# First graph layer of a four-layer GNN: edges visited in an order of their source, with one-hot matmuls in place of the scatter-add

### Which function is being tuned?

```python
# x (12500, 64); src, dst (400000,), sorted by dst
def _L0_gnn_ref(node_emb, edge_index, W1, b1, W2, b2, Wg, bg):
    src, dst = (edge_index[0], edge_index[1])
    pair_emb = jnp.concatenate([node_emb[src], node_emb[dst]], axis=-1)
    h = jax.nn.relu(pair_emb @ W1 + b1)
    interaction = h @ W2 + b2
    gate = jax.nn.sigmoid(interaction @ Wg + bg)
    gated = interaction * gate
    summed = jax.ops.segment_sum(gated, src, num_segments=N)
    counts = jax.ops.segment_sum(jnp.ones((src.shape[0],)), src, num_segments=N)
    return summed / jnp.maximum(counts, 1.0)[:, None]
...
x = _layernorm(x + _L0_gnn_ref(x, edge_index, ...))
x = _layernorm(x + _L1_gnn_ref(x, ..., src, dst))   # attention, summed by dst
x = _layernorm(x + _L2_gnn_ref(x, edge_index, ...)) # two GAT convolutions, summed by dst
x = _layernorm(x + _L3_gnn_ref(x, src, dst, ...))   # relational, summed by dst
```

### What was edited?

Ahead of the edge loop the kernel now sorts the edges into blocks of sources. Source `s` belongs to block `s % 98` with place `s // 98` in it. A first pass over the 125 chunks makes one-hot rows of each tile's blocks on VectorE and counts them on TensorE. A short stage on the counts works out where each block begins, rounded up to whole tiles of 128 edges. A second pass computes each edge's rank in its chunk and block by matmuls, places the edge's code (`dst * 256 + src // 98 + 1`) into a small 128 x 48 tile by a one-hot matmul, and three indirect DMAs per chunk add these, 16 codes per row, to one of three DRAM tables. The new edge loop has 135 steps of 24 tiles, in 6 groups of four. All edges of a tile have one block, so the source part is a one-hot matmul (three bf16 parts) with that block's 128 x 64 rows in SBUF, and the sum by source is a one-hot matmul added by VectorE to the block's rows in SBUF. Both read the block's number from SBUF into registers. The one gather per tile is now for `dst`. Ahead of the loop, the table of first rows is no longer scattered for this layer, and after it the five tables are no longer loaded.

The diff, cut to its core (the removed loop is shown above):

```diff
 NSMP = L // T
 GRP = 4
-GROUPS = [(g, min(GRP, T - g)) for g in range(0, T, GRP)]
-NG = len(GROUPS)
-ACCS = 5
+SW = 48
+GS = 16
+SG = SW // GS
+BK = 256
+FIVE = 5
+TS = 24
...
             tab = sb(c, "tab0", [P, K, 2 * D])
             node_block("pair", proj={
                 "of": (x_sb, w_pair[:, 0:2 * D], bias_pair[:, :], 2 * D, tab, 0),
-                "stores": [(tabB_d, D, 2 * D), (tabA_d, 0, D)],
-                "scatter": (firstrows_d, lambda k: tab[:, k, D:2 * D]), "head": (head0, tabB_d)})
-
+                "stores": [(tabB_d, D, 2 * D)]})
+            with phase() as c1:
+                block = c1.enter_context(nc.Block())
+
+                @block.vector
+                def _(dve):
+                    step = Steps(dve, sem("order_keep"))
+                    step(dve.tensor_copy(edge_sums[:, :, 0:D], tab[:, :, 0:D]))
...
+                    def _(pe):
+                        def body(j, r, n):
+                            hold(pe, s_hot, j + 1)
+                            if since(j, RING):
+                                hold(pe, s_cc, j - (RING - 1))
+                            for t in range(T):
+                                last = pe.matmul(bank[r][0:K, t:t + 1], lhsT=hot[r][:, t, :], rhs=onesb[:, 0:1],
+                                                 start=True, stop=True)
+                            last.then_inc(s_cnt, 1)
+                        chunk_loop(pe, body)
...
+                        def body(j, r, n):
+                            if since(j, RING):
+                                dve.wait_ge(s_cnt, j - (RING - 1))
+                            dve.tensor_tensor(hot[r][:, :, :], bc(iota_ps[:, 0:K], 1, [P, T, K]),
+                                              bc(blk_of[:, bass.ds(j * T, T)], 2, [P, T, K]),
+                                              ALU.is_equal).then_inc(s_hot, 1)
+                        chunk_loop(dve, body)
...
+                def _(pool):
+                    def moves(r, n, j):
+                        hold(pool, s_row, j + 1)
+                        hold(pool, s_to, j + 1)
+                        hold(pool, sorted_landed[r], n * (16 * SG) + 16)
+                        for i in range(SG):
+                            pool.indirect_dma_start(
+                                out=sorted_d[r], out_offset=bass.IndirectOffsetOnAxis(ap=target[r][:, i:i + 1], axis=0),
+                                in_=rows[r][:, i * GS:(i + 1) * GS], in_offset=None, compute_op=ALU.add)\
+                                .then_inc(sorted_landed[r], 16)
...
+                    def place_rows(j, r):
+                        hold(pe, s_put, j + 1)
+                        if since(j, 2):
+                            hold(pe, s_row, j - 1)
+                        for t in range(T):
+                            last = pe.matmul(bank[2 + r][:, 0:SW], lhsT=row_hot[r][:, t, :], rhs=col_val[r][:, t, :],
+                                             start=(t == 0), stop=(t == T - 1))
+                        last.then_inc(s_out, 1)
+
+                    def body(j, r, n):
+                        hold(pe, s_hot, j + 1)
+                        for g in range(NF):
+                            if g >= 2 or since(j, 1):
+                                hold(pe, s_ext, j * NF + (g - 1))
+                            ps = bank[g % 2]
+                            pe.matmul(ps[:, 0:FIVE * K], lhsT=aboveb[:, :],
+                                      rhs=hot[r][:, g * FIVE:(g + 1) * FIVE, :].rearrange("p t k -> p (t k)"),
+                                      start=True, stop=False)
+                            for u in range(FIVE):
+                                t = g * FIVE + u
+                                last = pe.matmul(ps[:, u * K:(u + 1) * K],
+                                                 lhsT=rows_of[:, t:t + 1].to_broadcast([D, P]),
+                                                 rhs=rank_rows[:, bass.ds(j, 1), :].rearrange("p c k -> p (c k)"),
+                                                 start=False, stop=(u == FIVE - 1))
+                            last.then_inc(s_rk, 1)
...
+                        for i in range(SG):
+                            last = pe.matmul(target_ps[:, i:i + 1], lhsT=by_row[:, i, :],
+                                             rhs=move_by[:, bass.ds(j, 1)], start=True, stop=True)
+                        last.then_inc(s_tg, 1)
+                        if since(j, 1):
+                            place_rows(j - 1, (r - 1) % RING)
+                    chunk_loop(pe, body)
+                    place_rows(CH - 1, (CH - 1) % RING)
...
+                    def take(j, r, n):
+                        act.wait_ge(s_out, j + 1)
+                        if since(j, RING):
+                            act.wait_ge(sorted_landed[r], n * (16 * SG) + 16)
+                        act.activation(rows[r][:, :], bank[2 + r][:, 0:SW], ACT.Copy).then_inc(s_row, 1)
...
+                    def mark(j, r):
+                        dve.tensor_tensor(hot[r][:, :, :], bc(iota_ps[:, 0:K], 1, [P, T, K]),
+                                          bc(blk_of[:, bass.ds(j * T, T)], 2, [P, T, K]), ALU.is_equal)\
+                            .then_inc(s_hot, 1)
+                    mark(0, 0)
+
+                    def body(j, r, n):
+                        step.chunk(j, 2 * NF + 4)
+                        if since(j, RING):
+                            dve.wait_ge(s_tg, j - (RING - 1))
+                        dve.tensor_scalar(begun[r][:, :], group_f[:, :], first_group[:, bass.ds(j, 1)], None,
+                                          ALU.is_ge).then_inc(s_beg, 1)
+                        for g in range(NF):
+                            dve.wait_ge(s_rk, j * NF + (g + 1))
+                            ps = bank[g % 2][:, 0:FIVE * K].rearrange("p (t k) -> p t k", k=K)
+                            dve.wait_ge(s_hot, j + 1)
+                            step(dve.tensor_tensor(picked[:, :, :], ps, hot[r][:, g * FIVE:(g + 1) * FIVE, :], ALU.mult))
+                            dve.sem_inc(s_ext, 1)
+                            step(dve.tensor_reduce(place[:, g * FIVE:(g + 1) * FIVE], picked[:, :, :], AX, ALU.add))
+                        mark(j + 1, (r + 1) % RING)
+                        step(floor_div(dve, to_row[:, :], place[:, :], SW))
+                        step(dve.scalar_tensor_tensor(to_col[:, :], to_row[:, :], -float(SW), place[:, :],
+                                                      ALU.mult, ALU.add))
+                        if since(j, RING):
+                            dve.wait_ge(s_out, j - (RING - 1))
+                        step(dve.tensor_tensor(col_val[r][:, :, :], bc(iota_ps[:, 0:SW], 1, [P, T, SW]),
+                                               bc(to_col[:, :], 2, [P, T, SW]), ALU.is_equal))
+                        dve.wait_ge(s_val, j + 1)
+                        step(dve.tensor_tensor(row_hot[r][:, :, :], bc(iota_ps, 1, [P, T, P]),
+                                               bc(to_row[:, :], 2, [P, T, P]), ALU.is_equal))
+                        dve.tensor_tensor(col_val[r][:, :, :], col_val[r][:, :, :],
+                                          bc(values_ps, 2, [P, T, SW]), ALU.mult).then_inc(s_put, 1)
+                        dve.wait_ge(s_tg, j + 1)
+                        if since(j, RING):
+                            dve.wait_ge(sorted_landed[r], n * (16 * SG) + 16)
+                        dve.tensor_tensor(target[r][:, :], target_ps, own_group[:, :], ALU.add).then_inc(s_to, 1)
+                        step.end_chunk()
+                    chunk_loop(dve, body)
+
...
+            def blocks_of(engine, j, g):
+
+                return nc.values_load_multi_w_load_instructions(
+                    k_row[0:1, bass.ds(j * TS + g * GRP, GRP)], engines=(ENGINES[engine],),
+                    min_val=0, max_val=K - 1)[1]
+
...
                 def body(j, r, n):
...
+                    if since(j, RING):
+                        sp.wait_ge(s_idx, j - (RING - 1))
+                    for a in range(RING):
+                        sp.dma_start(V[r][a][:, :], values_v[a][bass.ds(j * TS, TS), :]).then_inc(s_v[r], 16)
+                tile_loop(sp, body)
...
             def _(pool):
...
+                pool.iota(next_i[:, :], [[0, 1]], base=1, channel_multiplier=1).then_inc(s_io, 1)
 
                 def body(j, r, n):
...
+                    hold(pool, s_idx, j + 1)
+                    if since(j, RING):
+                        hold(pool, s_h, j * NG - (RING - 1) * NG)
+                    for t in range(TS):
+                        pool.indirect_dma_start(
+                            out=G[r][:, t, :], out_offset=None, in_=tabB_d,
+                            in_offset=bass.IndirectOffsetOnAxis(ap=idx[r][:, t:t + 1], axis=0)).then_inc(s_g[r], 16)
+                tile_loop(pool, body)
...
+                def spread(j, r, g):
+                    hold(pe, s_vs, j + 1)
+                    if g or since(j, 1):
```

(205 more changed lines are left out.)

511 lines of the change are left out of this document (335 added, 176 removed).

### What did one profiled run look like?

The page is one execution under the profiler, slowest core; times in us unless marked ns, Lnnn a source line. Parts: engine busy times, 40 slices in busy tenths (PEclk is TensorE's granted clock), DMA queues, the critical chain, the costliest instruction groups (busy, mean ns, idle before and its releaser), DMA issues. The chain is left out here.

```text
span 30664.0 us, 129659 instructions
## 1 busy us (share of the span) xinstructions
PE 5553.8 (18%) x27451; PEld 4198.2 (14%) x27451; DVE 9430.6 (31%) x11795; ACT 5106.8 (17%) x6160; POOL 22867.9 (75%) x20106
## 2 busy tenths in 40 slices
PE   1444444444444430000000000000000006000000
PEld 1333333333333320000000000000000003000000
DVE  1222222222222235555542222222222224222223
ACT  0111111111111112222211111111111113111111
POOL 4888888888888877777767777777777772777775
PEclk9666666666666655555555555555555558555555
DMA  5222222222222233333322222211222216111111
GB/s 200 30 29 29 30 29 29 29 29 29 29 29 29 29 66 98 96 96 96 95 63 50 49 49 49 49 42 46 49 49 49 49 45 280 49 48 48 48 48 36
DMA packets 1294489, 1780.95 MB, mean 58 GB/s; under 512 B 896726, under 2 KB 911886, under 8 KB 1275846
## 3 DMA queue, kind: packets, MB, share of 16 engines
q0 software_dynamic: 982496, 773.35, 17.6%
q1 hardware_dynamic: 230885, 476.02, 4.7%
q10 hardware_dynamic: 81025, 530.68, 4.3%
HBM read 890.75 MB, written 887.95 MB: 58 GB/s over the span
## 5 line engine op out<-in xcount | busy, mean ns | idle before, releaser
L668 POOL DMA_INDIRECT acc_d<-sums,idxs x3125 | 5143.9, 1646 | 952.1 <-issue 869.9
L661 POOL DMA_INDIRECT G<-tabA_d,idx x3125 | 3481.2, 1114 | 1009.3 <-issue 953.0
L905 POOL DMA_INDIRECT e_G<-y_d,e_idx x3125 | 3281.6, 1050 | 1102.2 <-issue 1065.2
L905 POOL DMA_INDIRECT c2e_G<-tabH_d,c2e_idx x3125 | 3297.4, 1055 | 1073.9 <-issue 1055.3
L905 POOL DMA_INDIRECT c1e_G<-tabH_d,c1e_idx x3125 | 3294.9, 1054 | 1076.4 <-issue 1057.8
L905 POOL DMA_INDIRECT e_G<-tabG_d,e_idx x3125 | 3273.6, 1048 | 1089.2 <-issue 1074.4
L731 PE MATMUL psum<-ident,H 128*64 128x128 f32 x3125 | 680.1, 352 | 5640.9 <-DVE H L785 5640.9
L785 DVE TENSOR_TENSOR H<-G,F 128x1600 f32<-128x1600 f32 x125 | 376.1, 3009 | 4125.8 <-DMA G<-tabA_d,idx 4125.7
L1048 PE MATMUL psum<-ident,fin_c 128*128 128x128 f32 x4 | 1.5, 487 | 8811.3 <-issue 8811.3
L1048 PE MATMUL psum<-ident,fin 128*128 128x128 f32 x4 | 1.5, 486 | 8783.1 <-PEq L145 4407.8
L702 ACT ACTIVATE HT<-psum 64x512 f32<-64x512 f32 x875 | 475.1, 543 | 5385.1 <-PE psum L731 5351.9
(11 more groups left out here) (415 smaller groups left out, 17117.7 us busy)
## 6 DMA issues: line engine op xcount, KB each, us to landing
state_d<-e_rows ACTq DMA_DIRECT2D x250, 825.0 KB
y_d<-yb SPq DMA_DIRECT2D x98, 2048.0 KB
state_d<-c1e_rows ACTq DMA_DIRECT2D x125, 825.0 KB
state_d<-c2e_rows ACTq DMA_DIRECT2D x125, 825.0 KB
firstrows_d<-zeros ACTq DMA_DIRECT2D x32, 3125.0 KB
Br<-firstrows_d SPq DMA_DIRECT2D x125, 800.0 KB
e_Br<-firstrows_d SPq DMA_DIRECT2D x125, 800.0 KB
G<-tabA_d,idx POOLq DMA_INDIRECT x3125
```

Of the source, the lines that this page charges most:

```text
L661: pool.indirect_dma_start(out=G[r][:, t, :], out_offset=None, in_=tabA_d, in_offset=bass.IndirectOffsetOnAxis(ap=idx[r][:, t:t + 1], axis= ...
L668: pool.indirect_dma_start(out=acc_d[t % ACCS], out_offset=bass.IndirectOffsetOnAxis(ap=idxs[r][:, t:t + 1], axis=0), in_=sums[r][:, t, :], ...
L905: pool.indirect_dma_start(out=G[r][:, t, :], out_offset=None, in_=table, in_offset=bass.IndirectOffsetOnAxis(ap=idx[r][:, t:t + 1], axis=0))\
```

### How fast was the old version?

| | |
|---|---|
| median of 3 runs | 30653.7 us (30637.94 to 30669.11) |
| the profiled execution's own time | 30665.7 us |
| its span | 30664.0 us |
| GpSimd (POOL) busy | 22867.9 us, 75% |
| VectorE (DVE) busy | 9430.6 us, 31% |
| TensorE (PE) busy | 5553.8 us, 18% |
| TensorE weight loads (PEld) busy | 4198.2 us, 14% |
| ScalarE (ACT) busy | 5106.8 us, 17% |
| DMA queues of GpSimd | 982496 packets, 773.35 MB |
| in 3000 to 6000 us: POOL, PE, DVE, ACT busy | 2456.65, 1341.08, 866.11, 464.04 us |
| in 3000 to 6000 us: granted clock of TensorE | 0.61 |

### What was expected?

GpSimd bounded the old loop; the new one was a chain of waiting engines at 7.0 us per group. 30654 - 10587 - 182 + 5670 + 2375 + 440 + 250 = 28620 us; forecast 28600, range 27500 to 30000.

### Faster or slower?

New time over old: 1.0885, so slower.

The changed kernel takes 33371.94 us (median of 8 runs, 33363.58 to 33375.23), the kernel before 30659.02 us beside it. The ratio is 1.0885, with a 95% interval of 1.0873 to 1.0897: it is slower by 2713 us, where 28600 us was forecast.

A forecast was written before the change was run, and what follows sets the result against it.

The forecast's parts named there:

- 1.40 us per gather: New edge loop: GpSimd's cost of one gather per tile, at least 4530 us for 135 x 24 gathers.
- 5.6 us per group of four tiles: New edge loop: GpSimd's gather time per group, below the 7.0 us estimated for the whole group.
- The strongest way to the slow side: New loop: TensorE's lower clock, serial hand-overs and register reads make groups 10.5 us, kernel about 31450 us; slower, chance 0.06.
- 7.0 us per group: New edge loop: estimated time of a four-tile group passing through waiting engines, 5670 us for 810 groups.
- interaction and combination at 1.16 and 1.00 us: New loop's groups: times of these two parts at the higher clock; the interaction 2.07 us at the lower.
- the loop's forecast of 5670 us: New edge loop: 810 groups at an estimated 7.0 us each, added back in the sum.
- The old loop's removal: Replaced edge loop: GpSimd's gathers, scatters and idle time fill the whole stage, so 10587 us go.
- The counting, block starts, sort and splitting: Ahead of the loop: sort 2375 us, counting 440 us, prefix sums, block starts and splitting 250 us.
- the sort is VectorE's: Sort ahead of the loop: VectorE sets its time, some 19 us per chunk, 2375 us for 125 chunks.
- the limit of the loop: New edge loop: doubted that GpSimd, at 5.6 us of gathers per group, stays the limit; a group takes 7.0 us.
- the 182 us for the scatter of first rows: One of the two scatters of first rows goes, half of 195.0 + 169.5, saving 182 us.

### Why was the prediction wrong?

The forecast was 28600 us, faster; the kernel takes 33372 us, slower by 2713 us.

**The main cause: an unbroken burst of 24 gathers stops the loop on TensorE until it is over.** The new loop is issued so that GpSimd gets a step's 24 indices at once and sends 24 indirect gathers in a row, 30 us. TensorE's results in that time reach the engines that wait for them up to 24 us late, and one of the six groups of each step takes 31.6 us in place of 8.5. A step takes 78.8 us; with the gathers left out it took 55.7 us, and with the same gathers sent four after each group 55.9 us. That is 22.9 us x 135 steps = 3.1 ms. With the gathers paced, and nothing else altered, the kernel took 30326 us against 33372 us, which turns the change from 8.9% slower into 1.1% faster.

**The step that failed: a gather was priced by GpSimd's time alone.** The prediction took 1.40 us per gather, 5.6 us per group of four tiles, and set it beside the other engines' work as if it cost them nothing as long as GpSimd was not the limit. GpSimd's price was even too high, 0.95 + 0.30 us. What was missing is what the burst does to TensorE. The old loop did not show it: there GpSimd sent gathers and scatter-adds in turn, 0.3 us between them, and TensorE's groups went on in 3.7 to 8.3 us beside that. But the profile before does show it in the last layer's final stage, where GpSimd sends 98 gathers in a row from 30350.49 us on. A matmul, a weight load and a matmul of that stretch, one of the gathers, and 16 of the same matmuls after its end:

```profile
30411.50 0.26 PE L404 MATMUL psum<-w_res,l3p_xT 64*128 64x64 f32 x1 [2.54 <-issue]
30411.77 0.94 POOL L1500 DMA_INDIRECT S<-state_d,last_i  x1 [0.30 <-issue]
30412.90 0.28 PEld L404 LDWEIGHTS psum<-w_res,l3p_xT 64*128 64x128 f32 x1 [2.52 <-issue]
...
30414.30 0.26 PE L404 MATMUL psum<-w_res,l3p_xT 64*128 64x64 f32 x1 [2.54 <-issue]
...
30493.78 3.67 PE L404 MATMUL psum<-w_res,l3p_xT 64*128 64x64 f32 x16
```

Beside the gathers TensorE starts one weight load or matmul every 1.40 us and waits for no other engine that the profile shows; after their end 16 such matmuls take 3.67 us. The strongest way to the slow side was named as a group of 10.5 us from hand-overs and register reads, so the direction was thought of, the mechanism was not.

**A term that was too small: 7.0 us per group.** The groups outside the burst take 9.3 us on average (55.9 / 6), 1.9 ms more over 810 groups. The sum took interaction and combination at 1.16 and 1.00 us, times of the higher clock. In the new loop the granted clock is 0.50 throughout. The combination takes 1.97 us there, which is 0.97 of the 2.3 us; the interaction, whose matmuls now start two at a time in the trace, takes 1.23. The rest is a chain in which each engine waits for the next: in a group of 8.9 us the source part takes 1.62 us, the bias 0.58, interaction and combination 3.2, then 0.9 us pass until VectorE's four additions begin, in which it reads the block numbers, then 1.3 us for the additions and 0.75 for the next comparison, which the next source part waits for. This term alone would not have made the kernel slower: with the gathers paced it is in the 30326 us. But those lie 1.7 ms above the forecast and above its range, so without the burst the forecast would have been right in direction only. Burst and groups together are the 5.0 ms between the loop's forecast of 5670 us and its 10640 us.

**What held.** The old loop's removal was right: 10587 us were forecast, 10573 measured. The counting, block starts, sort and splitting take 2771 us where 3065 were forecast, and the sort is VectorE's as said, some 18.5 us per chunk where 19 were forecast; TensorE, for which the forecast had no term there, is busy as long beside it (2254 us of 2520, VectorE 2197). It was also right that GpSimd would not remain the limit of the loop. Of the 182 us for the scatter of first rows less came: 100 us went ahead of the loop, and 38 behind it, where the five tables' loads went as well.

**What was thought of and is not the cause.** With TensorE's register reads taken away and the source part always from one block, the slow group stayed (29.8 us), as it did with the reads kept and only the addressing by register taken away (31.4 us), and with a third of the source part's matmuls, where the fetches of the loop's code fell from 462 packets to 45 (30.0 us). With plain copies of the same size from another queue it went, so the amount of data is not the cause either.

**What stays open.** Why TensorE advances so slowly beside the gathers. In the profile before its starts themselves come 1.40 us apart, so there it is not only that its results are signalled late. In the new loop its starts stand at their usual spacing and its ends are modelled, but its signals, 1.4 us and more apart, fit the same; that it is the same is not shown. That GpSimd never pauses cannot be the whole condition, since the old loop's gathers and scatter-adds did no harm, 0.3 us apart for 10 ms. They had one gather per 3.4 us (10587 / 3125), the burst one per 1.26, the paced loop one per 2.3 on average (55.9 / 24); whether the rate of gathers decides, or their number in a row (four did no harm, 24 did), was not tried. Nor was it tried which part of an indirect gather does it, the making of its descriptors or the way its data go.

The Trainium skill, "TensorE: Matmul & The Clock Gate", section "What's actually happening" of Part 1, has the half rate as the default that activity releases. The traces agree in part: 0.99 was granted in the sort, where TensorE is busy for 2254 of 2520 us, and 0.50 in the loop, where it is busy for 3638 of 7400; but with the gathers paced it was busy for 5151 of 7400 us by the trace, and 0.50 it stayed.

### What carries over to other kernels?

Do not send a whole step's indirect gathers in one run when TensorE works beside them, and look in the profile at hand for a stage where it already does: here the last layer had one. Give them out in small groups, tied to the progress of the consumer, even if GpSimd has time to spare; here that one wait was worth 3.05 ms (33372 to 30326 us). When a loop loses time and no engine is busy, look at the step's groups one by one: an average of 13 us per group hid five of about 9 us and one of 31.6. And when a loop is cut from one engine's work, price what is left as a chain at the clock that it will be granted.

### What did the runs show of the hardware?

- 24 indirect gathers in 30 us, each of 128 rows of 256 bytes, delayed what waits for TensorE by up to 24 us, while ScalarE and VectorE, once released, took their usual 0.38 and 0.42 us. Four such gathers in 5 us did not, nor did 24 plain copies of the same size issued in 12 us.
- Beside 98 gathers in a row, in the profile before, TensorE started one weight load or matmul per 1.40 us; without gathers 16 matmuls of the same line took 3.67 us. Gathers and scatter-adds in turn, 0.3 us apart, did not slow it: its groups took 3.7 to 8.3 us.
- TensorE's loop of three steps, about 1900 instructions in the trace, was fetched anew all through the loop (462 packets of 16 KB in the whole run); with a third of the source part's matmuls, about 1500 instructions, there were 45 packets.
